# Three PSUM banks in turn for small products and two for the scores, the third score tile one slot later

### What does this kernel compute?

```python
qkv = (xs @ qkv_w.T).reshape(b, s, 3, d)
q, k, v = ...                      # (b, 16, s, 16), bfloat16
scores = jnp.einsum('bhqd,bhkd->bhqk', q, k) / scale
attn = jax.nn.softmax(scores, axis=-1)
o = jnp.einsum('bhqk,bhkd->bhqd', attn, v)
o = jnp.transpose(o, (0, 2, 1, 3)).reshape(b, s, d)
return o.astype(jnp.float32) @ out_w.T
```

### What does the change do?

Bank 5 goes from the scores to the small products, which now use three banks in turn (2, 5, 6) and wait for the product three places before. The score tiles are counted through, c = 3x + j, and use banks 0 and 1 in turn; a tile waits until tile c-2 has been rounded. In each slot TensorE makes tile 2 of head x+1 behind the weighting and ahead of the small products, and tiles 0 and 1 of head x+2 where all three stood.

```diff
--- before.py
+++ after.py
@@ -1105,7 +1105,7 @@
 
         set_back(sems)
         let_go()
-        QUEUE, SCORED = 2, (0, 1, 5)
+        QUEUE = 3
         s_hin, s_resin, s_st2, s_mv2, s_va2, s_rs2, s_xn2 = (sem(n) for n in (
             "s_hin", "s_resin", "s_st2", "s_mv2", "s_va2", "s_rs2", "s_xn2"))
         s_st3, s_mv3, s_va3, s_rs3, s_xn3 = (sem(n) for n in ("s_st3", "s_mv3", "s_va3", "s_rs3", "s_xn3"))
@@ -1150,10 +1150,10 @@
             return at[name]
 
         def spare(n):
-            return ps[:, (2, 6)[n % 2], :]
+            return ps[:, (2, 5, 6)[n % 3], :]
 
         def spare_bf(n, rows, cols):
-            return banks_bf((2, 6)[n % 2], rows, cols)
+            return banks_bf((2, 5, 6)[n % 3], rows, cols)
 
         def here(seq):
             return 0 <= seq < NB
@@ -1256,17 +1256,18 @@
                                            start=(k == 0), stop=(k == KC - 1))
                     mm.then_inc(s_made, 1)
 
-                def scores1(x):
+                def scores1(x, pieces):
                     if not 0 <= x < HEADS_ALL:
                         return
                     b, h = divmod(x, H)
                     g = h // QUAD
                     pe.wait_ge(s_gA, 3 * (4 * b + g) + 3)
                     pe.wait_ge(s_gD, 2 * (4 * b + g) + 2)
-                    for j in range(NJ):
-                        if x:
-                            pe.wait_ge(s_rnd, NJ * (x - 1) + j + 1)
-                        pe.matmul(ps[0:HP, SCORED[j], 0:HQ], qTs[b % 2][:, g, j * HP:(j + 1) * HP],
+                    for j in pieces:
+                        c = NJ * x + j
+                        if c >= 2:
+                            pe.wait_ge(s_rnd, c - 1)
+                        pe.matmul(ps[0:HP, c % 2, 0:HQ], qTs[b % 2][:, g, j * HP:(j + 1) * HP],
                                   kzs[b % 2][:, h, :], start=True, stop=True).then_inc(s_u1, 1)
 
                 def to_keys(x):
@@ -1403,8 +1404,9 @@
                     for slot in range(H):
                         x = step * H + slot
                         weigh1(x - 2)
+                        scores1(x + 1, (2,))
                         beside(slot, step + 1, step - 1)
-                        scores1(x + 2)
+                        scores1(x + 2, (0, 1))
                         to_keys(x)
 
             @block.scalar
@@ -1421,7 +1423,7 @@
                         act.wait_ge(s_u1, NJ * x + j + 1)
                         if x >= 2:
                             act.wait_ge(s_exp1, NJ * (x - 2) + j + 1)
-                        act.copy(rounded[:, x % 2, j, :], ps[0:HP, SCORED[j], 0:HQ]).then_inc(s_rnd, 1)
+                        act.copy(rounded[:, x % 2, j, :], ps[0:HP, (NJ * x + j) % 2, 0:HQ]).then_inc(s_rnd, 1)
 
                 def exponential(x):
                     if not 0 <= x < HEADS_ALL:
```

### What does the profiler show before the change?

One profiled execution on the slowest core, in us unless ns is written; L12 is line 12 of the kernel. 1 busy time (PEld: TensorE's weight loads), 2 busy tenths in 40 slices (PEclk: granted clock), 3 DMA queues, 4 the chain that ended last, 5 costly groups with the idle time before them and its releaser, 6 DMA issues. The chain is left out here.

```text
span 2114.4 us, 25690 instructions
## 1 busy us (share of the span) xinstructions
PE 1481.8 (70%) x8874; PEld 1051.4 (50%) x8874; DVE 1089.5 (52%) x2379; ACT 801.2 (38%) x1497; POOL 348.3 (16%) x385
## 2 busy tenths in 40 slices
PE   1686858678686867677399982687887788753950
PEld 1435444454435444354288871455655566533840
DVE  2534345252534435252123331578888988952768
ACT  0332414142332404132122210678777787821310
POOL 0000000000000000000445532001122202222640
PEclk7797979788896979888699996689998899976975
DMA  8100000000000000000234301123323321214967
GB/s 254 44 3 18 0 19 0 20 0 15 5 0 19 0 19 0 20 0 15 94 100 130 120 31 30 26 54 83 79 64 93 84 69 43 77 30 161 301 196 240
DMA packets 140856, 135.16 MB, mean 64 GB/s; under 512 B 58950, under 2 KB 125067, under 8 KB 138574
## 3 DMA queue, kind: packets, MB, share of 16 engines
q1 hardware_dynamic: 117254, 82.22, 13.7%
q0 software_dynamic: 15024, 40.40, 5.7%
q10 hardware_dynamic: 8496, 11.52, 1.9%
HBM read 79.59 MB, written 62.97 MB: 67 GB/s over the span
## 5 line engine op out<-in xcount | busy, mean ns | idle before, releaser
L782 DVE TENSOR_REDUCE negm<-ps 128x3 f32<-128x1113 f32 x128 | 168.6, 1317 | 161.8 <-PE ps L538 160.4
L1434 ACT ACTIVATE wide<-wide,negm 124x371 bf16<-124x371 bf16 x384 | 208.8, 638 | 3.5 <-DVE negm L1537 3.5
L1424 ACT CAST wide<-ps 124x372 bf16<-124x372 f32 x384 | 156.8, 495 | 50.0 <-PE ps L1269 49.3
L1537 DVE TENSOR_REDUCE negm<-wide 124x3 f32<-124x1113 bf16 x128 | 167.1, 1305 | 3.8 <-ACT wide L1424 3.6
L692 POOL TENSOR_SCALAR vare<-mv 128x3 f32<-128x3 f32 x16 | 3.1, 195 | 925.1 <-DVE mv L710 925.1
L535 PE MATMUL ps<-wide 96*128 96x371 bf16 x384 | 115.2, 348 | 31.4 <-ACT negT L668 16.7
L564 PE MATMUL ps<-wide 99*128 99x384 bf16 x384 | 125.1, 341 | 4.8 <-ACT pT L682 4.8
L1282 PE MATMUL ps<-cb,wide 124*124 124x124 bf16 (+1 forms) x1152 | 106.1, 237 | 19.2 <-DVE qr L1548 12.9
L1282 PEld LDWEIGHTS ps<-cb,wide 124*124 124x124 bf16 (+1 forms) x1152 | 95.4, 149 | 43.3 <-DVE qr L1548 25.1
L682 ACT ACTIVATE big<-ps 128x1152 f32<-128x1152 f32 x64 | 72.3, 1130 | 112.9 <-PE ps L566 112.9
L517 PE MATMUL ps<-cb,big 128*96 128x128 bf16 x768 | 70.7, 251 | 59.0 <-DVE big L761 50.5
(11 more groups left out here) (298 smaller groups left out, 3079.8 us busy)
## 6 DMA issues: line engine op xcount, KB each, us to landing
wide<-parts SPq DMA_DIRECT2D x23, 640.0 KB, 5.1
wide<-w_expert SPq DMA_DIRECT2D x32, 384.0 KB, 3.9
slots<-cin ACTq DMA_DIRECT2D x1, 8480.0 KB, 41.0
big<-slots SPq DMA_DIRECT2D x32, 265.0 KB, 4.5
parts<-zero SPq DMA_DIRECT2D x32, 256.0 KB
raw<-qkv_flat SPq DMA_DIRECT2D x24, 184.5 KB
halves<-xg SPq DMA_DIRECT2D x8, 512.0 KB
parts<-zero SPq DMA_DIRECT2D x32, 115.0 KB
```

What stands on the lines that cost most here:

```text
L782: dve.tensor_reduce(negm[:, :, h], ps[:, base:base + 3, 0:S], AX, ALU.max, negate=True).then_inc(s_max, 1)
L1424: act.copy(rounded[:, x % 2, j, :], ps[0:HP, SCORED[j], 0:HQ]).then_inc(s_rnd, 1)
L1434: act.activation(probs[:, x % 2, j, 0:S], rounded[:, x % 2, j, 0:S], ACT.Exp, bias=negm[0:HP, j, x % H:x % H + 1], scale=1.0).then_inc(s_e ...
L1537: dve.tensor_reduce(negm[0:HP, :, x % H], rounded[:, x % 2, :, 0:S], AX, ALU.max, negate=True).then_inc(s_max1, 1)
```

### What were the times without the change?

| what | value |
|---|---|
| time, median of 3 runs | 2112.84 us (2111.68 to 2121.53) |
| time of the profiled execution | 2116.24 us |
| its span | 2114.4 us |
| granted TensorE clock, mean | 0.839 of full speed |
| TensorE matmul busy | 1481.8 us (70%) |
| VectorE busy | 1089.5 us (52%) |
| ScalarE busy | 801.2 us (38%) |
| GpSimd busy | 348.3 us (16%) |
| first to last rounding of scores | 1337.6 to 1858.2 us |
| stretch 1500 to 1570 us: TensorE, VectorE, ScalarE busy | 55.01, 59.18, 54.73 us of 70 |

### What happened to the run time?

New time over old: 1.0066, so slower.

| | before | after |
|---|---|---|
| time, median | 2113.94 us (13 runs, 2111.6 to 2121.53) | 2128.53 us (13 runs, 2124.4 to 2133.83) |
| ratio to before, 95% interval | 1 | 1.0066 [1.0055, 1.0077] |
| profiled execution, its span | 2116.24 us, 2114.4 us | 2129.55 us, 2127.8 us |
| granted TensorE clock, mean | 0.839 | 0.84 |
| first exponential of the first head to first exponential of the last | 521.1 us | 532.6 us |

The change made the kernel 0.66% slower. It grew by 11.5 us, of 13.4 us by which the span grew, so most of the loss lies in the stage that the change touches; the clock is the same. "Small banks" are those of the small products, and a light slot is one in which TensorE has little beside the attention work.

A forecast was written before the change was run, and what follows sets the result against it. No engine was taken to bound all 16 slots: VectorE, TensorE or ScalarE each bounds some. 2112.8 + 20 (late third score) - 4 (third small bank) gave about 2129 us; 2128 us was predicted, between 2108 and 2148.

The forecast's parts named there:

- slower by over 0.5%: Whole kernel: the outcome given chance 0.61, against 0.27 for within 0.5% and 0.12 for faster by over 0.5%.
- The loop in the light slots: In about five light slots, rounding, exponential, transposes, weighting and score form a loop that the late third score lengthens about 0.5 us.
- hid the late score: In slots bound by TensorE or VectorE, the later third score should be hidden and add no time.
- ScalarE's 50 us of idle time before: Where TensorE has large projections, it bounds and ScalarE waits for scores.
- The 20 us for it: Attention stage: five light slots times 8 sequences times 0.5 us for the late third score add 20 us.
- The third small bank, 4 us credited: Counting product and third column transpose: waits of at most 0.6 and 2.06 us go, little reaching the end; 4 us credited.
- The strongest way to a faster kernel: Column stretch bound by its two banks' round trip: 21 us won, light slots hiding the late score, 2092 us; no separate chance.

### Why was the prediction right, and where its sum was not?

The main cause of the slowdown is the place of the third score in TensorE's order: behind the weighting of the values, in the slot in which ScalarE already wants to round it (copy it out of PSUM). With that alone changed, and all banks as before, the kernel took 1.0061 [1.0039, 1.0084] of the time before; the whole change took 1.0066 [1.0055, 1.0077]. With the third score equally late but ahead of the weighting, and three score banks, it took 0.9988 [0.9975, 1.0001]: the loss was gone.

**The time.** 2128 us was forecast, between 2108 and 2148 us, and slower by over 0.5% as the likeliest case; 2128.53 us was measured.

**The loop in the light slots.** The prediction said that in about five light slots of a sequence's 16, those with little work for TensorE beside the attention, ScalarE sets the pace at about 2.6 us, and that a score made behind the transposes and the weighting adds about 0.5 us. It did: slots 2 and 8 went from 2.6 to 3.1 us, in each sequence nearly the same. In the trace after, the third score starts at 1558.97, 0.48 us behind the start of the weighting, and the rounding that waits for it at 1559.33, after 0.38 us of waiting. The waits of ScalarE for a score went from 15 to 121. VectorE's idle time before the maxima rose from 3.8 to 31.3 us, as was said. The two slots with the largest projections hid the late score, as forecast (4.0 and 4.9 us before, 4.1 and 4.9 us after). The prediction put ScalarE's 50 us of idle time before to the large projections; 42.2 us of it stand in slot 1, behind products that wait for the convolution. No term rested on that.

**The 20 us for it.** Slots 2 to 11 of all sequences lost 16.7 us, close to the 20, but not by that loop alone. With only the late score they lost 12.6 us (273.5 to 286.1 us in the traces), 1.0 us in a sequence in the middle (35.5 to 36.5 us). So the step "five slots times 8 sequences times 0.5 us" was too large. There were 33 slots under 2.75 us before, and not 40: seven in the first sequence, eight in the last and three in each of the others (2, 8 and 11). In a sequence in the middle slots 2 and 8 lost 0.5 us each, slot 11 0.3 and slot 7, which was not light, 0.7 us, while slots 3 and 10 gave 0.5 and 0.7 us back; the first and the last sequence lost more than 3 us each. The other slots won 3.4 us, which leaves 9.2 us in the stage of the second layer's attention, from the first exponential of the first head to that of the last.

**The two score banks.** The prediction listed no price for them, and that was its missing term. With only two banks each score waits for the rounding of the one two before it. The late score with two score banks (and two for the small products) took 1.0103 [1.0078, 1.0129], with three 1.0061 [1.0039, 1.0084]: about 0.4% or 9 us by the ratios, 7 us by the medians (2134.7 and 2127.75 us) and 5.3 us of the stage in the traces. The intervals just overlap, but each of the four runs with two banks is slower than each of the four with three (2133.04 to 2139.49 and 2126.95 to 2129.58 us), so the size is uncertain and the sign is not. In a sequence in the middle slots 6 and 12 were 0.3 us longer each with two banks. TensorE's idle time before scores, ended by roundings, was 46.7 us after the change and 5.3 us with three score banks. With the third score of the changed kernel moved ahead of the weighting, that wait stood ahead of the weighting and the large projections too: 0.31 us of it in each slot with a large projection, which grew by 0.4 to 0.5 us, and the kernel took 1.0129 [1.0103, 1.0155].

**The third small bank, 4 us credited.** It takes the waits away that were named: the product that counts the tokens of each expert no longer waits for an addition (TensorE's idle time before it fell from 25.0 to 16.1 us in 7 times), and the third transpose of the columns follows the second at once where it waited 2.06 us. What reaches the end is 3.0 us of the stage, about 0.4% or 8 us by the ratios of the changed kernel with and without the bank, and 6 us by the medians (2128.53 and 2134.7 us, against 2113.94 and 2113.83 us before; not timed side by side). VectorE's own work left little room, as was said: from slot 12 to slot 1 of the next sequence it was busy for 30.1 of 32.8 us before and mostly for 30.2 of 31.5 us after, for sequences in the middle. The strongest way to a faster kernel, in which all 21 us of these waits are won, did not come.

**The sum.** 20 - 4 = 16 us was forecast. The traces show 9.2 us for the late score, 5.3 us for the two score banks and -3.0 us for the third small bank, 11.5 us in all; the ratios show about 13, 9 and -8 us, 14 in all, and the medians 14, 7 and -6 us, 14.6 in all. Of the 13 us of the late score some may be chance: in the one execution that was traced, 4.0 us of its loss lay ahead of the first exponential. Each trace is one execution, and the timings have intervals of 2 to 5 us on either side, so the single terms are known to that. The forecast came out within 1 us by luck, because two errors cancel: the late score was priced too high by 6 to 11 us, and the two score banks, at 5 to 9 us, weren't priced.

The Trainium skill, Perfetto Trace Analysis, section "Matmuls", says that independent groups of matmuls should rotate through different PSUM banks, so that copying one out overlaps the next group. The runs agree for the small products (6 to 8 us lost with two banks in place of three) and for the scores (7 to 9 us lost with two in place of three). Since all eight banks of this kernel were in use, what one side gained the other gave. The Trainium skill, Perfetto Trace Analysis, section "Optimization Strategy", says that the same gap, repeated on the engine that should be saturated, can mean that SBUF or PSUM space is short. Here it was the order: the gap of 0.38 us before the third rounding of a light slot stood there, as long, with three score banks too.

### What carries over to other kernels?

When a piece of work is moved to a later slot of a software pipeline, list what the engine does between the event that starts the slot and that piece, and count it into the loop of every slot that has no slack: 0.64 us of weighting ahead of one 0.32 us score cost 0.5 us in each light slot, and nothing where a projection of 3.6 us set the pace. A bank given from one use to another has a price on the side that gives: in a program in which each engine works in order, a wait for a bank holds up everything behind it. Put such a wait where the engine would be waiting anyway, and not ahead of the long work: there it cost another 0.4 to 0.5 us in each slot with a large projection. Try the order of the work before its buffers: with three score banks, moving the late score ahead of the weighting took the loss from 0.61% to none.

### What did the runs show that was not expected?

- TensorE's busy time rose by 28.1 us (1481.8 to 1509.9) without more work, by more than the kernel lost. Part of it is the split of the three score matmuls into two and one: as a block they show as 0.64 us, apart as 0.48 and 0.32 us, and all 384 went from 93.0 to 120.8 us. But the split alone doesn't raise the total: in the kernel without a loss (third score late but ahead of the weighting, three score banks) they take 114.1 us and all matmuls 1482.0 us. The transposes of the probabilities went from 106.1 to 121.0 us; in a light slot nine of them show as 1.27 us where they showed as 0.68 us. How the 28.1 us divide is left open. Weight loads hardly changed (1051.4 and 1054.9 us). The Trainium skill, Perfetto Trace Analysis, section "Identifying the Most-Contended Engine", says that the busy share of matmuls measures badly how close a kernel is to its bound, since pipelined instructions look smaller, and that the arithmetic rate and the busy share of weight loads serve better. The traces agree in that the same 8874 matmuls showed 28.1 us more busy time, and the weight loads 3.5 us.
- The late score also gains in the heavy slots. With it ahead of the weighting and three score banks, the slots other than 2 to 11 took 516.0 - 273.2 = 242.8 us where they took 247.6 us before. From slot 12 to slot 1 of the next sequence VectorE stood idle for 24.5 us before and for 19.6 us there, over all sequences. What gives it its work sooner is left open, and the ratio of that kernel, 0.9988 [0.9975, 1.0001], doesn't show a gain beyond its uncertainty.
